# RWKV time mixing and a routed feed-forward on one core: y made transposed in column halves, with the diagonal written into A ahead of the levels

## The edit

- W_v is centred within each head once, at setup, so V and with it y have zero mean in each head.
- The diagonal (the sum over a head of r, u and k) is made right behind `ruk`, in slots 12 and 13 of `front` instead of in `tail`, and ScalarE writes it times the identity into A, in eight instructions of 128x128 in slot 14. Level 0 on VectorE waits for these. The one memset of A at setup goes.
- y is made transposed, with a 64-column half of V or of the state stationary, each head into its half of the partitions, 128 tokens moving.
- ScalarE squares it and copies it out. TensorE averages the squares over a head, VectorE adds the epsilon, GpSimd takes the power, TensorE spreads the reciprocal over the channels, and VectorE multiplies. The addition of the diagonal, the statistics, ScalarE's normalisation and the transposes of y go.

The diff, without the declarations of semaphores and the memset of `eps_y`:

```diff
@@ -127,9 +127,11 @@
         ones = sb("ones", [P, P], BF16)
         head_of = sb("head_of", [P, H])
+        head_avg = sb("head_avg", [P, H])
+        wv_mean = sb("wv_mean", [P, H])
         zero_col = sb("zero_col", [P, 1])
         spare = sb("spare", [P, 20])
-        eps_1, eps_y = (sb(n, [P, 8]) for n in ("eps_1", "eps_y"))
+        eps_1 = sb("eps_1", [P, 8])
         neg_half = sb("neg_half", [P, 8])
         expert_i = sb("expert_i", [P, E], I32)
@@ -183,11 +185,10 @@
         diag = sb("diag", [P, SUB, H])
         state = sb("state", [P, 2, SUB + 1, C])
-        y = sb("y", [P, SUB * H, HEAD])
-        stat_y = sb("stat_y", [P, SUB * H, 6])
-        mv_y = sb("mv_y", [P, SUB * H, 2])
-        rstd_y = sb("rstd_y", [P, 4, SUB * H])
-        yn = sb("yn", [P, SUB * H, HEAD])
+        yT = sb("yT", [P, TILE])
+        sqT = sb("sqT", [P, TILE])
+        var_y = sb("var_y", [P, SUB * H])
+        rstd_y = sb("rstd_y", [P, SUB, H])
         ynT = sb("ynT", [P, TILE])
         stat2 = sb("stat2", [P, SUB, 6])
@@ -405,7 +405,6 @@
                 g.iota(step_i[:, :], [[0, 1]], base=0, channel_multiplier=1)
                 g.iota(place, [[0, H * SUB], [1, P // 2]], base=0, channel_multiplier=0)
-                g.memset(A[:, :, :, :, :], 0.0)
                 g.memset(R[:, :, :, :], 0.0)
                 g.memset(state[:, :, :, :], 0.0)
@@ -455,7 +454,9 @@
             def tail(slot_no, a, q, b):
                 if slot_no == 7:
-                    rstd(mv_y, rstd_y, eps_y, SUB * H, "lny", a)
+                    until(pool, S["bc_ready"], a)
+                    pool.wait_ge(S["vary_ready"], a + 1)
+                    g.tensor_tensor(rstd_y[:, :, :].rearrange("p c h -> p (c h)"), var_y[:, :], neg_half[:, 0:SUB * H], ALU.pow).then_inc(S["lny_rstd"], 1)
             def rear(slot_no, r, q, b):
@@ -564,7 +565,6 @@
                 if slot_no == 9:
-                    until(act, S["y_sb"], n - 1)
                     act.wait_ge(S["k_ready"], n + 1)
                     a.activation(K[:, q, :], B2, ACT.Copy).then_inc(S["k_sb"], 1)
@@ -581,6 +581,13 @@
                     act.wait_ge(S["rate_ready"], n + 1)
                     a.activation(W[:, q, :], rate[:, :], ACT.Exp, scale=-1.0).then_inc(S["w_ready"], 1)
+                if slot_no == 14:
+
+                    act.wait_ge(S["dg_sb"], n + 1)
+                    for c in range(SUB):
+                        for hd in range(H):
+                            last = a.activation(A[:, q, c, hd, :], ident[:, :], ACT.Copy, scale=diag[:, c, hd:hd + 1])
+                    last.then_inc(S["a_init"], 1)
             def mid(slot_no, t, p, b):
@@ -591,12 +598,15 @@
                     act.wait_ge(S["kt_ready"], t + 1)
                     a.activation(kt[:, :, :].rearrange("p j c -> p (j c)"), B2, ACT.Copy).then_inc(S["kt_sb"], 1)
-                if slot_no == 8:
-                    act.wait_ge(S["lny_rstd"], t + 1)
-                    normal(SUB * H, lambda j: y[:, j, :], yn, rstd_y).then_inc(S["yn_ready"], 1)
-                if slot_no == 10:
-                    act.wait_ge(S["ynT_ready"], t + 1)
-                    a.activation(ynT[:, :], B5, ACT.Identity, bias=vecs[:, LNB:LNB + 1], scale=vecs[:, LNW:LNW + 1]).then_inc(S["ynT_sb"], 1)
+                if slot_no == 5:
+
+                    act.wait_ge(S["y_ready"], t + 1)
+                    a.activation(sqT[:, :], B5, ACT.Square).then_inc(S["sq_ready"], 1)
+                    a.activation(yT[:, :], B5, ACT.Copy).then_inc(S["y_sb"], 1)
+                if slot_no == 13:
+                    act.wait_ge(S["z_ready"], t + 1)
+                    until(act, S["o_ready"], t)
+                    a.activation(ynT[:, :], sqT[:, :], ACT.Identity, bias=vecs[:, LNB:LNB + 1], scale=vecs[:, LNW:LNW + 1]).then_inc(S["ynT_sb"], 1)
             def rear(slot_no, r, q, b):
@@ -682,7 +692,7 @@
                 if slot_no == 5:
-                    until(pe, S["ruk_ready"], n)
+                    until(pe, S["dg_sb"], n)
                     pe.wait_ge(S["xxx_ready"], n + 1)
                     m.matmul(B3, w1m[:, :], xxx[:, :], start=True, stop=True).then_inc(S["m1_ready"], 1)
@@ -696,7 +706,7 @@
                 if slot_no == 8:
-                    until(pe, S["dg_sb"], n - 1)
+                    until(pe, S["vary_ready"], n - 1)
                     if isinstance(n, int) and n == 1:
                         pe.wait_ge(S["rows_sb"], B + 2)
@@ -714,6 +724,12 @@
                     pe.wait_ge(S["d1t_ready"], n + 1)
                     m.matmul(B6, dw2[:, :], d1t[:, :], start=True, stop=True).then_inc(S["d2_ready"], 1)
+                if slot_no == 12:
+
+                    pe.wait_ge(S["ruk_ready"], n + 1)
+                    for c in range(SUB):
+                        last = m.matmul(B3[:, c * H:(c + 1) * H], ruk[:, q, c * P:(c + 1) * P], head_of[:, :], start=True, stop=True)
+                    last.then_inc(S["dg_ready"], 1)
             def mid(slot_no, t, p, b):
@@ -735,6 +751,8 @@
                 if lv == 0:
+                    if isinstance(t, int) and t == 0:
+                        pe.wait_ge(S["wv_step"], 3)
                     for j in range(SUB):
                         js = slice(j * P, (j + 1) * P)
@@ -758,12 +776,6 @@
                         last = m.matmul(B4[:, c * C:(c + 1) * C], kt[:, c, :], V[:, p, c, :], start=True, stop=True)
                     last.then_inc(S["kv_ready"], 1)
-                if slot_no == 3:
-
-                    until(pe, S["slot_ready"], t - 1)
-                    for c in range(SUB):
-                        last = m.matmul(B7[:, 128 + c * H:128 + (c + 1) * H], ruk[:, p, c * P:(c + 1) * P], head_of[:, :], start=True, stop=True)
-                    last.then_inc(S["dg_ready"], 1)
                 if slot_no == 4:
@@ -772,17 +784,33 @@
                         until(pe, S["state_ready"], SUB * t + c)
                         came_in = state[:, 0, SUB, :] if p == 1 and c == 0 else state[:, p, c, :]
+                        cs = slice(c * P, (c + 1) * P)
                         for hd in range(H):
-                            dst = B5[:, c * C + hd * HEAD:c * C + (hd + 1) * HEAD]
                             js = slice(hd * HEAD, (hd + 1) * HEAD)
-                            m.matmul(dst, A[:, p, c, hd, :], V[:, p, c, js], start=True, stop=False)
-                            last = m.matmul(dst, R[:, p, hd, c * P:(c + 1) * P], came_in[:, js], start=False, stop=True)
+                            m.matmul(B5[js, cs], V[:, p, c, js], A[:, p, c, hd, :], start=True, stop=False, tile_position=(0, hd * HEAD),
+                                     skip_group_check=True)
+                        for hd in range(H):
+                            js = slice(hd * HEAD, (hd + 1) * HEAD)
+                            last = m.matmul(B5[js, cs], came_in[:, js], R[:, p, hd, cs], start=False, stop=True, tile_position=(0, hd * HEAD),
+                                            skip_group_check=True)
                     last.then_inc(S["y_ready"], 1)
+                if slot_no == 6:
+
+                    until(pe, S["slot_ready"], t - 1)
+                    pe.wait_ge(S["sq_ready"], t + 1)
+                    for c in range(SUB):
+                        last = m.matmul(B7[:, 128 + c * H:128 + (c + 1) * H], sqT[:, c * P:(c + 1) * P], head_avg[:, :], start=True, stop=True)
+                    last.then_inc(S["vs_ready"], 1)
                 if slot_no == 10:
                     until(pe, S["route_step"], ROUTE_STEPS * (t - 1) + 1)
-                    pe.wait_ge(S["yn_ready"], t + 1)
-                    turn(B5, yn[:, :, :].rearrange("p (j h) d -> p j (h d)", h=H)).then_inc(S["ynT_ready"], 1)
+                    pe.wait_ge(S["y_sb"], t + 1)
+                    pe.wait_ge(S["lny_rstd"], t + 1)
+                    for c in range(SUB):
+                        for hd in range(H):
+                            last = m.matmul(B5[hd * HEAD:(hd + 1) * HEAD, c * P:(c + 1) * P], rstd_y[:, c, hd:hd + 1].to_broadcast([P, HEAD]),
+                                            ident[:, :], start=True, stop=True, tile_position=(0, hd * HEAD))
+                    last.then_inc(S["bc_ready"], 1)
             def rear(slot_no, r, q, b):
@@ -798,6 +826,8 @@
                     if not (isinstance(r, int) and r == TILES - 1):
                         pe.wait_ge(S["y_sb"], r + 2)
+                        if isinstance(r, int) and r + 3 >= TILES:
+                            pe.wait_ge(S["vary_ready"], r + 2)
                     pe.wait_ge(S["xn2_ready"], r + 1)
                     turn(B5, xn2).then_inc(S["h2T_ready"], 1)
@@ -882,8 +912,19 @@
             last.then_inc(S["prep_done"], 1)
+            def centre_wv():
+
+                heads = wv_s[:, :].rearrange("p (h d) -> p h d", h=H)
+                v.tensor_reduce(wv_mean[:, :], heads, AX.X, ALU.add).then_inc(S["wv_step"], 1)
+                dve.wait_ge(S["wv_step"], 1)
```

(37 more changed lines are left out.)

## The program it belongs to

```python
def _wkv6(r, k, v, w, u):
    ...
    def step(S, inputs):
        rt, kt, vt, wt = inputs
        kv = kt[..., :, None] * vt[..., None, :]
        y = jnp.einsum('bhi,bhij->bhj', rt, S + u[None, :, :, None] * kv)
        S = wt[..., :, None] * S + kv
        return (S, y)
    ...
...
v = (xv @ W_v).reshape(b, t, H, HEAD)
...
y = _wkv6(r, k, v, w, time_faaaa)
mean = y.mean(-1, keepdims=True)
var = y.var(-1, keepdims=True)
yn = ((y - mean) * jax.lax.rsqrt(var + LN_EPS)).reshape(b, t, c)
yn = yn * ln_w + ln_b
return yn @ W_o
```

## Where the time went without the edit

| | before |
|---|---|
| time, three runs | 961.54 us median (959.92 to 970.8) |
| profiled execution | 960.71 us, span 959.0 us |
| TensorE matmuls, busy in the span | 773.8 us (81%) |
| VectorE, busy in the span | 630.8 us (66%) |
| ScalarE, busy in the span | 343.9 us (36%) |
| GpSimd, busy in the span | 595.1 us (62%) |
| 250 to 350 us: TensorE, VectorE, ScalarE, GpSimd busy | 87.69, 86.90, 43.98, 75.55 us of 100 |
| 620 to 960 us: TensorE, VectorE busy | 281.83, 142.99 us of 340 |

### Its profile

One profiled execution on the slowest core, in us unless ns is written; L12 is line 12 of the kernel. 1 busy time (PEld: TensorE's weight loads), 2 busy tenths in 40 slices (PEclk: granted clock), 3 DMA queues, 4 the chain that ended last, 5 costly groups with the idle time before them and its releaser, 6 DMA issues. The chain is left out here.

```text
span 959.0 us, 16182 instructions
## 1 busy us (share of the span) xinstructions
PE 773.8 (81%) x4639; PEld 579.0 (60%) x4639; DVE 630.8 (66%) x2393; ACT 343.9 (36%) x711; POOL 595.1 (62%) x869
## 2 busy tenths in 40 slices
PE   3889988987988888888887721999999999999600
PEld 1456777656756765676666721677777777777500
DVE  1888999898878989979999543244333443344157
ACT  2433444543452445235433221333333343334100
POOL 5234668876777777768787666155555555555644
PEclk9989999999997998999999655899999999999855
DMA  5894000000000000000000001322223223321089
GB/s 135 332 413 158 1 9 21 18 15 18 20 18 11 20 15 20 12 21 17 14 18 24 24 24 37 98 72 75 81 80 83 81 68 97 83 68 51 29 249 276
DMA packets 75510, 69.69 MB, mean 73 GB/s; under 512 B 8879, under 2 KB 67106, under 8 KB 74419
## 3 DMA queue, kind: packets, MB, share of 16 engines
q1 hardware_dynamic: 57778, 47.69, 15.8%
q0 software_dynamic: 9216, 17.07, 5.5%
q10 hardware_dynamic: 8448, 4.20, 1.5%
HBM read 28.48 MB, written 42.53 MB: 74 GB/s over the span
## 5 line engine op out<-in xcount | busy, mean ns | idle before, releaser
L503 POOL DMA_INDIRECT back<-yo,dest x160 | 156.3, 977 | 59.3 <-issue 59.3
L631 ACT ACTIVATE hid<-bank,b_now 128x512 f32<-128x512 f32 x160 | 109.6, 687 | 178.0 <-PE bank L834 177.3
L842 PEld LDWEIGHTS bank<-w2s,hid 128*128 128x128 f32 x1280 | 149.1, 192 | 18.7 <-issue 18.7
L490 POOL DMA_INDIRECT sent<-pay,slot x128 | 133.8, 1045 | 36.1 <-issue 34.6
L734 PE MATMUL scores<-R,K 128*128 128x128 f32 x896 | 134.2, 298 | 22.9 <-DVE R L987 17.8
L734 PEld LDWEIGHTS scores<-R,K 128*128 128x128 f32 x896 | 120.7, 206 | 49.7 <-DVE R L987 30.5
L842 PE MATMUL bank<-w2s,hid 128*128 128x128 f32 x1280 | 149.2, 275 | 0.0
L834 PE MATMUL bank<-gotT,w1s 128*128 128x512 f32 x320 | 145.0, 596 | 0.0
L1108 DVE TENSOR_TENSOR yo<-bank,b_rep 128x512 f32<-128x512 f32 x40 | 27.7, 692 | 174.8 <-PE bank L842 169.4
L447 POOL TENSOR_TENSOR K<-K,total 128x256 f32<-128x256 f32 x96 | 72.1, 751 | 70.4 <-PE scores L734 70.3
L990 DVE COPY_PREDICATED A<-level_mask,scores 128x512 f32<-128x512 uint8 x112 | 99.0, 884 | 3.5
(11 more groups left out here) (181 smaller groups left out, 1432.4 us busy)
## 6 DMA issues: line engine op xcount, KB each, us to landing
sent<-hid SPq DMA_DIRECT2D x8, 1320.0 KB, 18.9
got<-sent SPq DMA_DIRECT2D x40, 264.0 KB, 2.8
back<-hid SPq DMA_DIRECT2D x8, 1024.0 KB, 19.7
hid<-back SPq DMA_DIRECT2D x32, 256.0 KB, 4.5
x_all<-in_attn_query_dram SPq DMA_DIRECT2D x16, 256.0 KB, 2.6
out_dram<-x_all ACTq DMA_DIRECT2D x16, 256.0 KB, 4.2
back<-yo,dest POOLq DMA_INDIRECT x160, 2.3
w1s<-in_ffn_w_dram SPq DMA_DIRECT2D x8, 256.0 KB, 2.9
```

The lines of the kernel that those rows point to most:

```text
L490: g.indirect_dma_start(out=sent[:, :], out_offset=bass.IndirectOffsetOnAxis(ap=slot[:, q, k:k + 1], axis=0), in_=pay[:, q, k // TOPK, :], ...
L503: g.indirect_dma_start(out=back[:, :], out_offset=bass.IndirectOffsetOnAxis(ap=dest[:, i % FT, j:j + 1], axis=0), in_=yo[:, q, j, :], in_o ...
L631: a.activation(hid[:, i % 2, f, :], bank[f][:, :], ACT.Gelu_apprx_tanh, bias=b1_now[:, half, f:f + 1]).then_inc(S["gelu_ready"], 1)
L842: last = m.matmul(bank[4 + q][:, j * C:(j + 1) * C], hid[:, q, f, j * P:(j + 1) * P], w2s[:, buf, f, :], start=(f == 0), stop=(f == FB - 1))
```

## Expected

The prediction took the first stage to be bound by the loop of waits through TensorE and VectorE, each about 87% busy. Net 2.2 us in each of 16 tiles gave 35 us: 995 us, range 950 to 1025.

## Measured

The edit cost 4.2% of the run time.

The changed kernel took 1001.23 us, the median of four runs (1000.25 to 1002.21). The kernel before, run four times beside it, took 959.92, 961.54, 970.07 and 970.8 us, a median of 965.81. The ratio is 1.0422, 95% interval 1.0384 to 1.0459, slower. It is what the two shorter runs of the kernel before give (960.73 us in the middle of the two); against the median of all four it would be 1.037.

What follows compares the result with a forecast made beforehand.

Steps and rivals of the forecast that it cites:

- The total and its direction: Whole kernel: net 2.2 us lost in each of 16 tiles, 35 us; chance 0.68 for slower by over 1%.
- The diagonal lands on the path to level 0: Between ruk and level 0: product, copy, eight ScalarE writes add 4.3 us, 0.9 in every second tile; 2.6 on average.
- Averages and broadcast at about 1 us a tile, partly in present waits: On TensorE: spread by squares and broadcast of the reciprocal, less the transposes, add about 1 us, partly in present waits.
- Column halves side by side as the way to be faster: TensorE's halves run in parallel, VectorE's relief counts fully, writes hide: about 1.5 us a tile back, 938 us; faster: chance 0.2.
- VectorE's relief gives back 1.5 us a tile: On VectorE, where it ran without a gap: less work for y gives back some 1.5 us.
- Added setup less a memset cancels: At setup: some added work and the memset that goes cancel, so no net time.

## Review

### Why the forecast of 995 us held, and which of its steps did not

**Main cause.** The first stage is a closed loop in which TensorE, VectorE, ScalarE and GpSimd hand each tile back and forth, and the change made that loop longer: 1001.23 us against 965.81, a ratio of 1.0422 and 39.2 us between the spans of the two traces. The larger part comes from the new way of making y. Put on top of the diagonal's new path, it took the kernel from 975.82 to 1001.23 us, 25 us, and as much between the spans of the traces. The smaller part is the making of the diagonal ahead of level 0: as the only change to the kernel before, it gave those 975.82 us (ratio 1.0142), 14 us. Inside y's rework two costs show by being removed; both lie on TensorE's way from y over `xxx`, the mixed input from VectorE, to the logits. One is a longer wait for xxx with a clock at half behind it: idle matmuls in that wait won 15 us by the times and 19 by the ratios. The other is the average of the squares ahead of the mixing product, with the wait for the variance: in a kernel with the idle matmuls and with ScalarE's writes of A off the path, moving the averages later and the K projection earlier won 18 us more (from 0.0103 above the kernel before to 0.0081 below it).

**The total and its direction: right, in part by luck.** 995 us (950 to 1025) was forecast and 1001.23 measured. Of the forecast's 35 us, the diagonal was to bring 42 (2.6 in each of 16 tiles), and y's rework was to save some 8 (1 us more on TensorE, 1.5 less on VectorE; the three terms give 2.1 us a tile, not the 2.2 written). Measured were 14 and 25 us. Two errors of about 30 us cancelled.

**The diagonal lands on the path to level 0: right in kind, mis-sized.** The forecast was 4.3 us more in a tile without a turn of the hardware loop and 0.9 in one with a turn. On VectorE, from the copy of the logits to the next level 0, the kernel before took 8.00 us in the five looped tiles without a turn and 11.22 us in the four with one; the changed kernel takes 10.93 us in each. So a tile without a turn grew by 2.9 us there, and one with a turn did not grow. The eight ScalarE writes take 2.44 us together, not 3.3. The mean of 2.6 us also took every second tile for one with a turn, where 4 of 16 have the gap. The larger fault is the step from there to the time: 2.6 us for each of 16 tiles supposed that the rest of the loop stayed as it was. With the diagonal's path alone the looped tile was no longer than before (32.36 against 32.55 us), as the part from level 0 to the logits became shorter by 1.2 us. The path cost 14 us, nearly all before the loop, and taking the writes off it in the changed kernel won 14 by the times and 17 by the ratios.

**Averages and broadcast at about 1 us a tile, partly in present waits: failed.** Moving the averages out of the way and reordering the projections won 18 us in the medians; in the traces the looped tile went from 31.83 to 30.78 us, 1.05 less. The averages stood ahead of the product that feeds VectorE's `shifted`, the mixed inputs of the other projections, and the variance, which VectorE makes behind `shifted`, held back the decay projection by 1.44 us in a tile. The work was priced and its place was not. What the averages and the order of the projections are worth apart was not measured.

**Column halves side by side as the way to be faster: the mechanism came, the gain did not.** The 16 products of y took 3.7 us before (193.91 to 197.60) and 2.0 us after (319.73 to 321.70). The Trainium skill, TensorEngine Tiling (Array Packing), section Key Properties, says that different tiles can work in parallel; the two traces agree. But xxx from VectorE came hardly sooner: it began 9.2 us behind level 0, where most of the looped tiles before had 9.2 to 9.8. So TensorE's wait grew from 0.87 to 2.52 us, also since the diagonal's product (1.05 us) had left that place. Behind it the granted clock was 0.53, close to the lower level of 1.2 GHz, for 3.5 us, and two steps of 1.1 us took 1.89 and 1.92. The forecast missed this altogether. The Trainium skill, TensorE: Matmul & The Clock Gate, Part 1, describes a clock that is low by default and released by activity; with the wait filled by matmuls it stayed at 1.00 from 250 to 450 us, which agrees.

**VectorE's relief gives back 1.5 us a tile: not shown.** VectorE's busy time from 250 to 350 us fell from 86.90 to 74.39 us, and in the changed kernel this became waits. With the writes off the path, the wait filled and the averages moved, the looped tile takes 30.78 us against 32.55 before, 1.77 less, and the kernel 951.54 us against 959.92. That is near the forecast 1.5, but the kernel before stood 14.2 us ahead of level 0 at four turns of the hardware loop, 1.58 us for each looped tile, and this one has no such gap. From level 0 to the logits it took 22.75 us against 23.12. What the relief alone is worth stays open.

**Added setup less a memset cancels: nearly so.** Level 0 of the second tile starts 8.4 us later after the change, but little of that is setup. The first tile's ruk starts 0.8 us later (35.37 against 34.58), with the centring of W_v ahead of it on VectorE. With the diagonal's path as the only change ruk is not later, yet level 0 of the first tile starts 4.2 us later and that of the second 7.7. So the diagonal's path cost nearly its forecast 4.3 us in the first tile and 3.5 in the second. Taking ScalarE's writes off the path in the changed kernel did not bring this back (77.34 us for the second tile, against 76.87): in the first tile the diagonal's product was still made on TensorE ahead of level 0's scores, and level 0 began at 40.04 us there, against 35.90 in the kernel before. In the second the moved writes stand ahead of another step of ScalarE; whether that is what costs was not tried.

The costs are shown by removing them, with A started from the identity, and so without the diagonal's values, in each kernel where the writes are moved. There is no kernel with the true diagonal that keeps the 8 us gain.

### What to carry to other kernels

In a software pipeline where engines hand a tile back and forth, price an operation by its slot in the closed loop, not by its length: 1.05 us of TensorE work a tile moved behind the product that others wait for, together with a reordered pair of projections, was worth 18 us. Making TensorE faster just ahead of a wait can cost time, when the longer wait brings the clock down for the steps behind it; idle matmuls in the wait are the quick test. When costs are added up to a total, test each with its own run, since the sum can come out right from wrong parts, as it did here. And before a gain is put down to less work on an engine, cut the tile's period at fixed points: here a gap at the loop's turn that had gone was nearly as large as the whole gain.

### What was not expected of the hardware

- Eleven idle matmul calls a tile made the kernel faster: 1001.23 to 986.17 us, with the granted clock from 0.95 to 1.00 between 250 and 450 us. In the kernel before, eight idle matmul calls a tile in another wait brought nothing (959.26 us against 959.92), though the clock was full in six looped tiles and these took 4.9 us less; it was not full in the three behind them, which took 4.6 us more.
- The gap on VectorE at each turn of the hardware loop is in the kernel before (3.4 to 3.7 us) and in its filled form (3.7 to 4.1 us, 15.4 in 4 turns). It is in no variant of the changed kernel, not even where level 0 waits for at most 0.3 us in the loop, and not in the kernel before with the diagonal's path alone, where a wait of 2.6 to 3.0 us for ScalarE stands in its place. The DMA queues' table has this line for the kernel before, and 44 packets for its filled form:

```profile
q14 instruction: 45, 0.36, 0.1%
```

and for the changed kernel:

```profile
q14 instruction: 24, 0.19, 0.1%
```

The other kernels have 23 to 26, and among them is the one with the diagonal's path alone, which has as many VectorE instructions as the kernel before (2393). More loads of instructions go with the gap; that they make it was not tried.
